# Wide-row value placement, evictions by halves and new engine orders in a gated cross-attention block with a mixture of experts

## The edit

Values lie in `vn` and `vbd` as (head in the half, half, batch, 16 values and a one), so that one head's row is 136 elements wide for all batches, ones included, and 12 DMAs place them instead of 24. They are issued behind five weight pieces instead of three, and before x of batches 2 and 3. The keys are evicted and spread by halves (8 heads), the queries evicted by halves, each with its own signal. All engine lists are reordered.

```diff
-VW = P + HPM
+VC = DK + 1
+VW = HPM * VC
-        vn = sb("vn", [LK, B, D])
-        vbd = sb("vbd", [P, B, KD, NB, VW])
+        vn = sb("vn", [LK, HPM, KD, B, VC])
+        vbd = sb("vbd", [P, NB, HPM, KD, B, VC])
...
-            def spread_values(h):
-                sp.wait_ge(a_vn, h + 1)
-                if h == 0:
-                    sp.wait_ge(w_vzero, 1)
-                    sp.wait_ge(w_vones, 1)
-                bs = slice(2 * h, 2 * h + 2)
+            def spread_values():
+                sp.wait_ge(a_vn, 2)
+                sp.wait_ge(w_vzero, 1)
+                sp.wait_ge(w_vones, 1)
                 for j in range(HPM):
...
-                        sp.dma_start(vbd[r - i * P:e - i * P, bs, :, i, j * DK:(j + 1) * DK],
-                                     vn[r - j * LK:e - j * LK, bs].rearrange("k b (m c) -> k b m c", m=KD)[
-                                         :, :, :, j * DK:(j + 1) * DK]).then_inc(l_v[h], 16)
+                        sp.dma_start(vbd[r - i * P:e - i * P, i, j].rearrange("p m b c -> p (m b c)"),
+                                     vn[r - j * LK:e - j * LK, j].rearrange("p m b c -> p (m b c)")).then_inc(l_v, 16)
...
             for n, (src, _, _) in enumerate(ffn_pieces):
-                if n == 3:
-                    spread_values(0)
                 if n == N_WHOLE:
+                    spread_values()
                     for b in range(2, B):
                         load_batch(b)
-                    spread_values(1)
                     sp.wait_ge(w_flo_dve, 1)
                 sp.dma_start(ffn_whole[:, n % N_WHOLE], src).then_inc(l_ffn[n], 16)
...
-                if s == 0:
-                    pe.wait_ge(a_qT, b + 1)
-                    pe.wait_ge(a_kbd, b + 1)
+                if s in (0, 2):
+                    pe.wait_ge(a_qT, KD * b + m + 1)
+                    pe.wait_ge(a_kbd, KD * b + m + 1)
...
-                  mm(ps_c[:, m * VW:(m + 1) * VW], pT[0:rows, t, at], vbd[0:rows, b, m, i],
+                  mm(ps_c[:, m * VW:(m + 1) * VW], pT[0:rows, t, at], vbd[0:rows, i, :, m, b],
...
 # TensorE, as far as the first chunk
-            turn_ctx(); keys(); values(0); values(1); turn_x(0); bias_through_wo()
-            queries(0); scores(0, 0); scores(0, 1); scores(0, 2); turn_p(0, 0, 0)
-            scores(0, 3); scores(0, 4); turn_x(1); turn_p(0, 0, 1); turn_p(0, 0, 2); scores(0, 5)
-            scores(0, 6); attend(0, 0); scores(0, 7); turn_p(0, 1, 0); queries(1); turn_p(0, 1, 1)
-            turn_p(0, 1, 2); scores(1, 0); scores(1, 1); attend(0, 1); scores(1, 2); scores(1, 3); turn_o(0)
-            out_proj(0); scores(1, 4); scores(1, 5); turn_p(1, 0, 0); turn_p(1, 0, 1)
-            scores(1, 6); turn_p(1, 0, 2); scores(1, 7); turn_x2(0); attend(1, 0); route(0)
-            gate_up(0, 0); gate_up(0, 1); turn_p(1, 1, 0); turn_p(1, 1, 1); gate_up(0, 2); turn_coefs(0)
+            turn_ctx(); keys(); turn_x(0); values(0); queries(0); values(1)
+            scores(0, 0); scores(0, 1); bias_through_wo(); scores(0, 2); turn_x(1); turn_p(0, 0, 0)
+            scores(0, 3); queries(1); scores(0, 4); scores(0, 5); turn_p(0, 0, 1); turn_p(0, 0, 2)
+            scores(0, 6); turn_p(0, 1, 0); scores(0, 7); attend(0, 0); scores(1, 0); scores(1, 1)
+            turn_p(0, 1, 1); turn_p(0, 1, 2); attend(0, 1); scores(1, 2); scores(1, 3); turn_o(0)
+            out_proj(0); scores(1, 4); turn_p(1, 0, 0); turn_p(1, 0, 1); scores(1, 5)
+            turn_p(1, 0, 2); attend(1, 0); turn_x2(0); scores(1, 6); scores(1, 7); turn_p(1, 1, 0)
+            route(0); gate_up(0, 0); gate_up(0, 1); turn_p(1, 1, 1); gate_up(0, 2); turn_coefs(0); down(0, 0)
...
 # ScalarE, as far as the sixth piece
-            ctx_out(); gains_tanh(); values_out(0); wr_hi(); values_out(1); weights_hi(0); queries_out(0)
-            weights_hi(1); exps(0, 0); exps(0, 1); weights_hi(2); exps(0, 2); exps(0, 3); probs_out(0, 0)
-            exps(0, 4); weights_hi(3); exps(0, 5); exps(0, 6); weights_hi(4); exps(0, 7); probs_out(0, 1)
-            queries_out(1); weights_hi(5); exps(1, 0); exps(1, 1); attended_out(0); exps(1, 2); exps(1, 3)
+            gains_tanh(); ctx_out(); values_out(0); wr_hi(); queries_out(0, 0); values_out(1); queries_out(0, 1)
+            exps(0, 0); exps(0, 1); weights_hi(0); probs_out(0, 0); exps(0, 2); weights_hi(1); exps(0, 3)
+            exps(0, 4); weights_hi(2); exps(0, 5); exps(0, 6); queries_out(1, 0); exps(0, 7); queries_out(1, 1)
+            probs_out(0, 1); weights_hi(3); weights_hi(4); exps(1, 0); exps(1, 1); weights_hi(5); attended_out(0)
...
 # VectorE, as far as the first scores of batch 1
-            invariants(); norm_stats(0); bv_spread(); gain_half(); norm(0); keys_out(); wr_lo(); x_out(0)
-            norm_stats(1); sum_columns(); bias_gained(); weights_lo(0); maxima(0, 0); maxima(0, 1); maxima(0, 2)
-            maxima(0, 3); norm(1); maxima(0, 4); probs_out(0, 0, 1); probs_out(0, 0, 2); x_out(1); maxima(0, 5)
-            maxima(0, 6); norm_stats(2); maxima(0, 7); normalise(0, 0); probs_out(0, 1, 1); probs_out(0, 1, 2)
+            ones(); invariants(); norm_stats(0); gain_half(); norm(0); keys_out(0); keys_out(1); x_out(0)
+            norm_stats(1); bv_spread(); wr_lo(); maxima(0, 0); maxima(0, 1); norm(1); bias_gained(); x_out(1)
+            maxima(0, 2); weights_lo(0); maxima(0, 3); maxima(0, 4); maxima(0, 5); probs_out(0, 0, 1)
+            probs_out(0, 0, 2); maxima(0, 6); maxima(0, 7); norm_stats(2); normalise(0, 0); maxima(1, 0)
...
 # GpSimd, as far as the first chunk
-            values_zero(); inv_std1(0); keys_spread(0); inv_std1(1); keys_spread(1); weights_lo(1); weights_lo(2)
-            weights_lo(3); keys_spread(2); inv_std1(2); biased(0); weights_lo(4); weights_lo(5); inv_std1(3)
-            biased(1); biased(2); inv_std2(0); keys_spread(3); hidden_lo(0, 0); hidden_lo(0, 1); gate(0, 3)
+            values_zero(); inv_std1(0); keys_spread(0, 0); keys_spread(0, 1); inv_std1(1)
+            keys_spread(1, 0); biased(0); biased(1); keys_spread(1, 1); weights_lo(1); keys_spread(2, 0)
+            keys_spread(2, 1); inv_std1(2); weights_lo(2); biased(2); weights_lo(3); inv_std1(3); weights_lo(4)
+            weights_lo(5); inv_std2(0); keys_spread(3, 0); keys_spread(3, 1); hidden_lo(0, 0); hidden_lo(0, 1)
...
-            consts = np.concatenate([... head columns of ones ...])
+            wv = np.ascontiguousarray(np.asarray(L0_xattn_Wv).reshape(DC, KD, HPM, DK).transpose(0, 2, 1, 3).reshape(DC, D))
```

More of the change, by code:

```diff
@@ L50 @@
 SM_W = SM_BO + D
-CS_MASK, CS_ONES = P, P + HPM
-CS_IOTA = CS_ONES + NB * HPM
+CS_MASK, CS_IOTA = P, P + HPM
 CS_W = CS_IOTA + E
@@ L120, in build @@
         pT = sb("pT", [P, TPB, KD * NB, P])
-        rden = sb("rden", [P, TPB, KD, HPM])
+        rden = sb("rden", [P, TPB, HEADS])
         on = sb("on", [P, TPB, D])
@@ L164, in build @@
         (l_consts, l_small, l_wq, l_wk, l_wv, l_wo, l_wr) = sems("l_consts l_small l_wq l_wk l_wv l_wo l_wr")
-        l_x, l_v = sems("l_x0 l_x1 l_x2 l_x3"), sems("l_v0 l_v1")
-        (l_c,) = sems("l_c")
+        l_x = sems("l_x0 l_x1 l_x2 l_x3")
+        l_c, l_v = sems("l_c l_v")
         l_ffn = sems("l_wg0 l_wg1 l_wu0 l_wu1 l_wd0 l_wd1")
@@ L271, in _ @@
             PARTS = ((0, 0), (0, 1), (1, 0))
[L273 to L277, removed]
             def bias_through_wo():
@@ L291, in turn_x @@
                 elif b == 1:
-                    pe.wait_ge(a_qT, 1)
+                    pe.wait_ge(a_qT, KD)
                 else:
@@ L315, in queries @@
                                   start=(k == 0), stop=(k == KD - 1))
-                last.then_inc(a_q, 1)
+                    last.then_inc(a_q, 1)
             def keys():
@@ L321, in keys @@
                 for m in range(KD):
-                    last = mm(ps_s[:, m, 0:B * LK], wk[:, m * P:(m + 1) * P], cT[:].rearrange("p b k -> p (b k)"),
-                              start=True, stop=True)
-                last.then_inc(a_k, 1)
+                    mm(ps_s[:, m, 0:B * LK], wk[:, m * P:(m + 1) * P], cT[:].rearrange("p b k -> p (b k)"),
+                       start=True, stop=True).then_inc(a_k, 1)
             def values(h):
@@ L370, in attend @@
                 if t == 0:
-                    pe.wait_ge(l_v[b // 2], 16 * N_SPREAD)
-                    if b == 0:
-                        pe.wait_ge(w_vones, 1)
+                    pe.wait_ge(l_v, 16 * N_SPREAD)
                 for m in range(KD):
@@ L376, in attend @@
                         rows, at = (P, m * (NB - 1) + i) if i < NB - 1 else (REST, KD * (NB - 1) + m)
-                        last = mm(ps_c[:, m * VW:(m + 1) * VW], pT[0:rows, t, at], vbd[0:rows, b, m, i],
+                        last = mm(ps_c[:, m * VW:(m + 1) * VW], pT[0:rows, t, at], vbd[0:rows, i, :, m, b],
                                   start=(i == 0), stop=(i == NB - 1))
@@ L402, in turn_x2 @@
                 if b + 1 < B:
-                    pe.wait_ge(a_qT, b + 2)
```

(124 more changed lines are left out.)

72 lines of the change are left out of this document (5 added, 67 removed).

## What the kernel has to compute

```python
x = x + jnp.tanh(g_xattn[0]) * xattn(layernorm(x), ctx, ctx, Wq, bq, Wk, bk, Wv, bv, Wo, bo)
x = x + jnp.tanh(g_ffn[0]) * ffn(layernorm(x), router, experts_gate, experts_up, experts_down, shared_...)
# x: (32, 256, 256) f32; ctx: (32, 77, 128) f32; 16 heads of 16
# xattn: out = softmax((q Wq + bq)(k Wk + bk)^T / 4) (v Wv + bv); out @ Wo + bo
# ffn: silu(x Wg) * (x Wu) @ Wd, for one shared expert (256 wide) on all tokens, plus
#      8 routed experts (128 wide), weighted by the top 2 of softmax(x @ router)
```

## Where the time went without the edit

| | |
|---|---|
| time, median of 3 runs | 197.81 us (197.04 to 212.67) |
| the profiled execution: its own time, its span | 198.22 us, 195.4 us |
| busy: PE, PEld, DVE, ACT, POOL | 170.9, 155.0, 99.2, 87.9, 99.5 us |
| DMA | 10161 packets, 11.96 MB; 5709 packets under 512 B |
| chain that ended last | PE 71%, the queue of SyncE (SPq) 13%, DMA 5%, POOL 3%; SPq at L219, the placement of values, 11% |

### Its profile

How to read it: one execution, slowest core, us unless ns; L and a number is a source line. 1 busy time by engine, 2 the same in 40 slices (tenths; PEclk the granted TensorE clock), 3 DMA queues, 4 the chain that set the end, 5 groups by cost and what they waited for, 6 DMA issues and landing times.

```text
span 195.4 us, 3523 instructions; the slowest of 8 cores (191.4 to 195.4 us)
## 1 busy us (share of the span) xinstructions
PE 170.9 (87%) x1196; PEld 155.0 (79%) x1196; DVE 99.2 (51%) x290; ACT 87.9 (45%) x270; POOL 99.5 (51%) x115
## 2 busy tenths in 40 slices
PE   0596866771899999999999999999999999999983
PEld 0364455561577999999999999999999999999982
DVE  1258372495147765259454455254864555545421
ACT  2136832905427343593652234486553263433340
POOL 8247920993906042642545254844105465835780
PEclk9999679998569999999999999999999999999998
DMA  4892139332000014000004110000035000051001
GB/s 127 227 319 87 13 49 302 56 56 97 0 0 0 3 29 188 3 0 0 3 5 176 44 54 0 0 0 3 0 77 198 2 3 0 2 218 54 0 0 54
DMA packets 10161, 11.96 MB, mean 61 GB/s; under 512 B 5709, under 2 KB 8609, under 8 KB 9633
## 3 DMA queue, kind: packets, MB, share of 16 engines
q1 hardware_dynamic: 10145, 11.76, 19.6%
HBM read 10.36 MB, written 1.08 MB: 59 GB/s over the span
## 4 chain that ended last, share of the span: by engine, by line
PE 71%; SPq 13%; DMA 5%; POOL 3%; issue 2%; ACT 2%; DVE 2%; DVEq 0%; POOLq 0%; ACTq 0%
PE ps_gu L443 28%; PE ps_d L465 12%; SPq L219 11%; PE ps_c L377 7%; PE ps_s L343 6%; PE ps_c L396 5%; DMA cin<-in_ctx 2%; DMA ffn_whole<-in_wd 2%; PE ps_a L314 2%; PE ps_b L362 2%; POOL h L911 1%; PE ps_s L322 1%; ACT pr L527 1%; SPq L205 1%; PE ps_c L362 1%
## 5 line engine op out<-in xcount | busy, mean ns | idle before, releaser
L911 POOL TENSOR_TENSOR h<-ffn_whole,h 128x256 fp32r<-128x256 f32 x40 | 29.2, 741 | 31.5 <-ACT h L580 31.3
L443 PE MATMUL ps_gu<-x2T,wg 128*128 128x256 f32 x240 | 37.6, 292 | 0.0
L527 ACT ACTIVATE pr<-ps_s,mx 128x77 f32<-128x77 f32 x128 | 30.4, 340 | 11.5 <-DVE mx L671 11.3
L443 PE MATMUL ps_gu<-x2T,wu 128*128 128x256 f32 x240 | 35.1, 282 | 0.0
L465 PE MATMUL ps_d<-wd,h 128*128 128x256 f32 x240 | 34.5, 287 | 0.5 <-POOL h L911 0.4
L343 PE MATMUL ps_s<-kbd,qT 128*128 128x308 f32 x64 | 25.2, 509 | 10.5 <-ACT pr L527 9.4
L443 PEld LDWEIGHTS ps_gu<-x2T,wg 128*128 128x128 f32 x240 | 31.8, 189 | 0.7
L465 PEld LDWEIGHTS ps_d<-wd,h 128*128 128x128 f32 x240 | 30.4, 188 | 1.4 <-ACT h L580 0.8
L443 PEld LDWEIGHTS ps_gu<-x2T,wu 128*128 128x128 f32 x240 | 31.3, 188 | 0.0
L906 POOL TENSOR_TENSOR ffn_whole<-ffn_whole 128x256 f32<-128x256 f32 x32 | 23.3, 735 | 13.6 <-DVE ffn_whole L783 8.7
L565 ACT ACTIVATE ffn_whole<-ps_gu 128x256 f32<-128x256 f32 x31 | 12.0, 386 | 29.5 <-PE ps_gu L443 29.5
(11 more groups left out here) (97 smaller groups left out, 211.0 us busy)
## 6 DMA issues: line engine op xcount, KB each, us to landing
ffn_whole<-coef_scratch SPq DMA_DIRECT2D x4, 1024.0 KB, 4.9
ffn_whole<-in_wg SPq DMA_DIRECT2D x2, 640.0 KB, 8.5
ffn_whole<-in_wu SPq DMA_DIRECT2D x2, 640.0 KB, 8.3
ffn_whole<-in_wd SPq DMA_DIRECT2D x2, 640.0 KB, 6.0
x<-in_x SPq DMA_DIRECT2D x4, 256.0 KB, 6.8
out<-x SPq DMA_DIRECT2D x4, 256.0 KB, 2.2
wq<-in_wq SPq DMA_DIRECT2D x1, 256.0 KB, 5.6
wo<-in_wo SPq DMA_DIRECT2D x1, 256.0 KB, 6.1
```

The costliest lines, as they stand in the source:

```text
L443: last = mm(ps_gu[:, n_ch % 2, at:at + S], w2[:, w, k, m * P:(m + 1) * P], x2T[:, b % 2, a, k], start=(n == 0), stop=(n == 3 * KD - 1))
L527: last = nc.scalar.activation(pr[:, t, m, at:at + LK], ps_s[:, s % 2, j * LK:(j + 1) * LK], ACT.Exp, bias=mx[:, s, j:j + 1])
L911: G.tensor_tensor(h2[:, n_ch % HBUF, 1], hf[:, n_ch % HBUF], f32(h2[:, n_ch % HBUF, 0]), ALU.subtract).then_inc(f_hlo, 1)
```

## On the chip

Change in run time: -6.1%.

The changed kernel takes 185.19 us (median of 4 runs, 184.86 to 186.10) against 197.71 us before; the ratio is 0.939, with a 95% interval of 0.9339 to 0.944. Ratios and intervals are taken from fast runs alone, without the slow one of 212.67 us before, so this ratio is not quite the quotient of the two medians. The forecast was 188.5 us, in a range of 184 to 194.

What follows compares the result with a forecast made beforehand. TensorE was taken to bound the part from the first feed-forward chunk on, so its start sets the time: 197.8 us, less 10.5 for the earlier start, plus 1 lost behind it, about 188.5 us; range 184 to 194.

Steps and rivals of the forecast that it cites:

- the start of the first chunk: Start of the first feed-forward chunk, 64.4 us before; predicted near 53.5 us, 10.5 us earlier.
- what the new orders spoil behind it: Loss on TensorE behind the first feed-forward chunk's start, taken as 1 us; about 4 us of idle time to win there.
- the sixth piece's place in the queue: SyncE's queue: sixth weight piece loaded only after 24 placements, holding ScalarE; predicted to land near 35 instead of 46.2 us.
- where it blocks nobody: Claim that the sixth weight piece, landed near 35 us instead of 46.2, no longer holds up any engine.
- the next limit: GpSimd's new list, predicted to limit next: batch 0's second normalisation stands behind two key spreads and four weight subtractions.
- GpSimd's chain behind batch 0's last score: GpSimd's operations from that score, expected at 32 us: 17 to 18 us, releasing batch 0's second normalisation near 49.5 us.
- The stretch from the release to the first chunk: Normalisation, turn, eviction and routing, from the release near 49.5 us to the first chunk's start near 53.5.
- The rival: Strongest way to no gain: last score near 36 us, GpSimd's chain 21 us, chunk at 60, time 194.5; no own chance.

## Review

### Why the time came out as forecast, and the step that failed

The change gained 12.5 us (197.71 to 185.19 us, ratio 0.939, 0.9339 to 0.944), where 9.3 were forecast. The main cause is that two blockades ahead of the first feed-forward chunk went together. One was ScalarE's wait of 7.0 us for the sixth piece of the feed-forward weights, queued behind 24 value placements. The other was VectorE's normalisation of batch 2, which took 4.15 us, because GpSimd made an addition and a split of a weight piece (a subtraction of 2.9 us) at that time; a pair of that shape takes 0.73 us when nothing holds it. The piece delayed batch 1's exponentials from the first on, the normalisation those from the second on, and the two ended 1.2 us apart.

In the old orders this was shown by taking them away one by one: the new placement alone, which takes away the first, took 194.3 us; one move of two additions on GpSimd, which takes away most of the second, 197.2 us alone, no measurable difference; the two together 187.1 us, 10.3 of the 12.5 us. The new orders with the eviction by halves get past the blockades in more ways than that one move: with the old placement they took 191.0 us, 6.6 us less than before, although ScalarE still waited 7.3 us for the piece. Which of the reordered steps, or the halves, these 6.6 us come from is not shown.

*That the time moves only by the start of the first chunk, less what the new orders spoil behind it:* held. That start moved from 64.2 to 52.5 us, and from it to the end the kernel takes 131.0 us after and 131.2 before. The 1 us taken as lost behind it was not lost. With the old orders and the new placement some 1.2 us are in fact lost there: 132.4 us, with the one move on GpSimd and without it. Not all of the earlier start is waiting that is gone: 6.5 of the 11.8 us are TensorE's idle time, 5.2 its busy time, at a granted clock of 0.95 instead of 0.83 from 15 us to the first chunk.

*That the sixth piece's place in the queue held ScalarE, and that the new queue frees it:* held as a mechanism. The piece is issued at 27.5 instead of 41.8 us, and ScalarE splits it at 34.9 us without a wait. With the new orders and the old queue ScalarE waited 7.3 us again, and the time was 191.0 us. For this wait it is the place in the queue that counts: with all 24 old placements kept, and only the last 12 moved behind the piece, the wait was gone too, and the kernel took 195.3 us.

*That with the piece landed early nothing else holds batch 1 until GpSimd's list does:* this step failed. The forecast wrote that the piece lands "where it blocks nobody" and named GpSimd's chain as "the next limit". In the old orders the next limit was VectorE's normalisation, and freeing the piece made it worse: 5.94 us instead of 4.15, since both splits then ran back to back. With the placement and its place in the queue changed alone the first chunk started at 60.2 us, not near 53.5. The new orders remove this too: the normalisation of batch 2 takes 1.93 us, two maxima of batch 1 stand ahead of it, and on GpSimd an addition that waits for it stands ahead of the later splits. The forecast took the new orders for a pure cost, and its sum came out because it counted a start that the queue alone does not give. To this extent the number was luck.

*That GpSimd's chain behind batch 0's last score takes 17 to 18 us and releases the second normalisation:* held as a mechanism, at 18.5 us, from 28.7 to 47.2 us. The score came at 28.7 us and not at 32, and it is the new orders with the eviction by halves that bring it forward (29.8 us with the old placement; 34.0 us with the old orders and the new placement; 35.9 us before). The stretch from the release to the first chunk took 5.3 us instead of 4.0, with TensorE at 0.62 of its full clock from 48.0 us on: four score products took 2.26 us there and 1.20 us at 36 us. These misses partly cancel. The start was 11.8 us earlier instead of 10.5; by the forecast's own terms (64.4 less 53.5) it should have written 10.9, for a time of 187.9 us.

*The rival, a last score near 36 us and a chain of 21 us:* did not come. Its terms add up to a first chunk at 61 us and a time of 195.4, where 60 and 194.5 were written.

That GpSimd's list sets the start does not mean that the release can simply be moved up: with that one step ahead of two splits of weight pieces the kernel took 190.4 us, because the normalisation, released 3.7 us earlier, then took 5.41 us beside the splits, and TensorE behind it ran at 0.52 of its full clock from 49.5 to 58.6 us.

Not tried: the halves of keys and queries by themselves, the new list of each engine by itself, and the width of a placement's rows apart from the number of placements.

### What to carry to other kernels

An engine that is busy in the profile can be standing still. When an operation has two durations in one trace, lay the timelines of VectorE and GpSimd side by side before taking the mean. Two blockades that end close together hide each other, and each undone alone can show little or nothing (3.2 and 0.2 us here, against 10.3 for both); undo both before judging either. On an engine that shares something with another, an operation that waits for a semaphore can be worth its wait, if it keeps a long operation from starting at the wrong time.

### What the runs showed of the hardware

A pair of 128x256 normalisations (one tensor input, in SBUF) takes 0.73 us on VectorE. It took 4.15 us beside an addition of 1.27 us and a weight split of 2.93 us on GpSimd, and 5.41 to 6.00 us beside two such splits back to back (5.78 us), behind which it ended by 0.2 us or less in three kernels. The profile shows this as busy time, not as a wait. The maxima, which read PSUM, took 0.44 to 0.48 us each, beside the same splits as elsewhere. The Trainium skill, on its page "SBUF — State Buffer", section "Who interferes with whom", says that VectorE's second port pair is GpSimd's only one and is held for whole instructions, that `tensor_scalar` can use both pairs when its operands meet certain conditions, that `tensor_reduce` never contends, and that the later one blocks entirely. The traces agree with that rule, with 5.94 us beside 5.78 us of splits.

A placement occupies the queue of SyncE for 0.79 us on average with rows of 544 B (9.46 us for 12) and 0.86 us with pieces of 64 B (10.35 us for the first 12; the second 12 took 12.32 us, 2.87 of them for one). The change cut the packets under 512 B from 5709 to 688, and an issue became only 0.07 us shorter; that the placements hold the queue for 9.5 us instead of 22.7 comes mostly from their number.

With the second normalisation released ahead of two splits, TensorE waited 3.5 us for it, and then the granted clock was 0.6, 0.5 and 0.7 in the three slices from 46.8 to 60.8 us. Of its two levels 0.5 is the lower, 1.2 GHz; the other two are means of it and the upper one, 2.4 GHz. The changed kernel, where the same wait is 2.1 us, has 0.7 and 0.8 in two slices of 4.6 us. A chunk's first six products took 1.63 us instead of 0.96. So a wait ahead of a dense stretch cost more than itself: it was 1.4 us longer, the first chunk came 2.4 us later, and the stretch from it to the end took 132.6 instead of 131.0 us.
